# An attention and SwiGLU block on eight cores: the order of the projections at the start, and of VectorE's work in the tail

## What was changed

At the start TensorE projects its own half of keys and values first, then x's third transpose, then q. The keys' transpose comes next, and the transpose of q's first head is put between the two parts of the second half's key projection. The transpose of q's second head goes behind the first scores. Two warm-up matmuls are taken out. ScalarE, VectorE, GpSimd and the loads of Wkv and Wq follow: q's copy to SBUF is made head by head, and the keys' transpose and x's last group are evacuated between the two heads. ScalarE's split of the second Wq goes behind the evacuation of the second half's keys and values. The first keys' transpose gets another PSUM tile. In the tail VectorE's list is reordered, and the last output projection goes from behind the feed-forward's second chunk to behind its first.

```diff
@@ -171,7 +171,7 @@
 
         CONSTS, F_DMAS, F_CASTS = 6, 6, 6
 
-        AT_START, AT_X, AT_KEYS = 11, (2, 4), 2
+        AT_START, AT_X = 11, (2, 4)
 
         def item_of(n):
             if n < LAST:
@@ -251,12 +251,12 @@
         def _(sp):
             for g in range(2):
                 sp.dma_start(x_tiles(g), x_v[g]).then_inc(x_loaded[g], 16)
+            sp.dma_start(wkv_raw[:, :, :], w_kv.rearrange("(c p) n -> p c n", p=P)).then_inc(wkv_loaded, 16)
             sp.dma_start(wq_raw[0][:, :, :], wq_v[0]).then_inc(wq_loaded[0], 16)
-            sp.dma_start(wkv_raw[:, :, :], w_kv.rearrange("(c p) n -> p c n", p=P)).then_inc(wkv_loaded, 16)
             sp.wait_ge(x_loaded[1], 16)
             for g in range(2, NT // PT):
                 sp.dma_start(x_tiles(g), x_v[g]).then_inc(x_loaded[g], 16)
-            sp.wait_ge(wkv_loaded, 16)
+            sp.wait_ge(wq_loaded[0], 16)
             sp.dma_start(wq_raw[1][:, :, :], wq_v[1]).then_inc(wq_loaded[1], 16)
             for k in range(2):
                 sp.dma_start(wo_raw[k][:, :, :], wo_v[k]).then_inc(wo_loaded[k], 16)
@@ -318,9 +318,9 @@
                 x_rstds(g)
             for g in range(2, NT // PT):
                 x_rstds(g)
+            k_rsqrt(0)
             q_rsqrt(0, 0)
             q_rsqrt(0, 1)
-            k_rsqrt(0)
             pool.wait_ge(q_normed, 2)
             wq_split(1)
             k_rsqrt(1)
@@ -382,7 +382,10 @@
                 act.wait_ge(q_mm, k + 1)
                 for hd in range(1 if k else 2):
                     act.activation(q_units(q_sq, k, hd), q_units(ps, k, hd), ACT.Square).then_inc(q_squared, 1)
-                act.activation(q32[:, :], ps[:, :], ACT.Copy).then_inc(q_copied, 1)
+                    act.activation(q_units(q32, k, hd), q_units(ps, k, hd), ACT.Copy).then_inc(q_copied, 1)
+                    if k == 0 and hd == 0:
+                        kt_evac(0, ps_s[0][:, OWN:W])
+                        x_evac(3)
 
             def qt_evac(k, hd, ps):
                 act.wait_ge(qt_mm, 2 * k + hd + 1)
@@ -410,21 +413,19 @@
                 act.activation(oT[e % 2][0][:, columns(e)], ps_out[:, bank(e)], ACT.Copy).then_inc(ot_hi, 1)
 
             act.dma_start(g_col[:, :], g_norm.rearrange("(c p) -> p c", p=P), allow_slow_non_contiguous=True).then_inc(g_loaded, 16)
-            wq_split(0)
+            act.wait_ge(wkv_loaded, 16)
+            act.activation(wkv[0][:, :, :], wkv_raw[:, :, :], ACT.Copy).then_inc(wkv_hi, 1)
             act.wait_ge(g_loaded, 16)
             x_evac(0)
-            act.wait_ge(wkv_loaded, 16)
-            act.activation(wkv[0][:, :, :], wkv_raw[:, :, :], ACT.Copy).then_inc(wkv_hi, 1)
+            wq_split(0)
             x_evac(1)
+            kv_evac(0, ps_out)
+            x_evac(2)
             q_evac(0, ps_s[1])
-            x_evac(2)
-            kv_evac(0, ps_out)
             qt_evac(0, 0, ps_s[0][:, 0:OWN])
-            x_evac(3)
-            wq_split(1)
-            kt_evac(0, ps_s[1][:, 0:OWN])
             qt_evac(0, 1, ps_s[1][:, OWN:W])
             kv_evac(1, ps_aux)
+            wq_split(1)
             exps(0)
             kt_evac(1, ps_out[:, OWN:W])
             exps(1)
@@ -556,7 +557,7 @@
             def q_norm(k, hd=1):
 
                 dve.wait_ge(q_rnorm, q_step(k, hd))
-                dve.wait_ge(q_copied, k + 1)
+                dve.wait_ge(q_copied, q_step(k, hd))
                 n = NT if k else HT
                 nc.vector.tensor_tensor(q_units(q32, k, hd), q_units(q32, k, hd),
                                         q_sums(rnorm, k, hd).unsqueeze(2).broadcast_to((P, n, DH)), ALU.mult).then_inc(q_normed, 1)
@@ -629,27 +630,27 @@
                 x_norm(g)
             for g in range(2):
                 x_apply(g)
-            wq_split(0)
+            dve.wait_ge(wkv_hi, 1)
+            nc.vector.tensor_tensor(wkv[1][:, :, :], wkv_raw[:, :, :], wkv[0][:, :, :], ALU.subtract).then_inc(wkv_lo, 1)
             dve.wait_ge(g_loaded, 16)
             x_split(0)
             x_norm(2)
             x_split(1)
+            wq_split(0)
             x_norm(3)
-            dve.wait_ge(wkv_hi, 1)
-            nc.vector.tensor_tensor(wkv[1][:, :, :], wkv_raw[:, :, :], wkv[0][:, :, :], ALU.subtract).then_inc(wkv_lo, 1)
             x_apply(2)
+            k_norm_sum(0)
+            x_apply(3)
+            x_split(2)
+            k_norm(0, ps_out)
             q_norm_sum(0, 0)
-            x_apply(3)
+            kt_split(0, ps_s[0][:, OWN:W])
+            x_split(3)
+            q_norm(0, 0)
             q_norm_sum(0, 1)
-            q_norm(0, 0)
-            x_split(2)
-            k_norm_sum(0)
+            v_split(0, ps_out)
             qt_split(0, 0, ps_s[0][:, 0:OWN])
             q_norm(0, 1)
-            x_split(3)
-            k_norm(0, ps_out)
-            kt_split(0, ps_s[1][:, 0:OWN])
-            v_split(0, ps_out)
             qt_split(0, 1, ps_s[1][:, OWN:W])
             k_norm_sum(1)
             k_norm(1, ps_aux)
@@ -769,16 +770,16 @@
             out_split(2 * k - 1)
             q_norm_sum(k + 1)
             p_split(n + 2)
-            sum_unit(2 * k, 2)
+            q_norm(k + 1)
             den_inverse(2 * k - 1)
             p_split(n + 3)
+            sum_unit(2 * k, 2)
+            y_add(2 * k - 1)
             sum_unit(2 * k, 3)
-            sum_fold(2 * k)
-            y_add(2 * k - 1)
-            q_norm(k + 1)
             p_split(LAST)
             for hd in range(2):
                 qt_split(k + 1, hd, ps_aux[:, hd * OWN:(hd + 1) * OWN])
+            sum_fold(2 * k)
             p_split(LAST + 1)
             sum_half(WHOLE)
             fold_half(WHOLE)
@@ -787,12 +788,12 @@
             den_inverse(2 * k)
             p_split(LAST + 3)
             sum_half(WHOLE + 1)
-            fold_half(WHOLE + 1)
-            wo_split(k + 1)
             out_split(WHOLE)
             y_add(2 * k)
+            fold_half(WHOLE + 1)
             p_split(LAST + 4)
             den_inverse(WHOLE)
+            wo_split(k + 1)
             p_split(LAST + 5)
             sum_half(WHOLE + 2)
             fold_half(WHOLE + 2)
@@ -804,8 +805,8 @@
             sum_half(WHOLE + 3)
             fold_half(WHOLE + 3)
             out_split(WHOLE + 2)
+            den_inverse(WHOLE + 2)
             y_add(WHOLE + 1)
-            den_inverse(WHOLE + 2)
             y_add(WHOLE + 2)
             dve.wait_ge(y_added, WHOLE + SPLIT)
             rows_moments(0, rows_stats(0, 0))
@@ -815,8 +816,8 @@
             summed = rows_residual(0, centred)
             rows_moments(0, rows_stats(0, summed))
             sum_half(WHOLE + 4)
+            fold_half(WHOLE + 4)
             rows_norm(0)
-            fold_half(WHOLE + 4)
             y_add(WHOLE + 3)
             den_inverse(WHOLE + 4)
             out_split(WHOLE + 4)
@@ -1030,18 +1031,16 @@
             for g in range(2):
                 x_transpose(g)
                 warm_up(AT_X[g], ps_out[:, 0:OWN], warm)
+            kv_project(0, ps_out, range(HT))
+            x_transpose(2)
             q_project(0, ps_s[1])
-            kv_project(0, ps_out, range(PT))
-            x_transpose(2)
-            kv_project(0, ps_out, range(PT, HT))
+            x_transpose(3)
+            k_transpose(0, ps_s[0][:, OWN:W])
+            kv_project(1, ps_aux, range(PT))
             q_transpose(0, 0, ps_s[0][:, 0:OWN])
-            x_transpose(3)
-            kv_project(1, ps_aux, range(PT))
-            k_transpose(0, ps_s[1][:, 0:OWN])
+            kv_project(1, ps_aux, range(PT, HT))
+            scores(0)
             q_transpose(0, 1, ps_s[1][:, OWN:W])
-            kv_project(1, ps_aux, range(PT, HT))
-            warm_up(AT_KEYS, ps_s[0][:, OWN:W], warm)
-            scores(0)
             pe.wait_ge(qt_lo, 2)
             scores(1)
             pe.wait_ge(v_lo, 1)
@@ -1058,7 +1057,7 @@
                         q_project(k + 1, ps_aux)
                     scores(n + AHEAD)
                     if s == AT_DEN_ODD and k >= 1:
-                        pe.wait_ge(q_copied, k + 2)
+                        pe.wait_ge(q_copied, q_step(k + 1))
                         denominators(2 * k - 1)
                     if s == AT_Y_ODD and k >= 1:
                         project(2 * k - 1)
@@ -1180,7 +1179,6 @@
                     down(KO - 1)
                 if u == 0:
                     denominators(ITEMS - 1)
-                if u == 1:
                     project(ITEMS - 1)
                 if u % KO >= LAG:
                     down(u - LAG)
```

## The computation

```python
x = L0_attn_x                                   # (4, 1024, 256), float32
# attention, one key/value head for 16 query heads of 128
xn = _layernorm(x, g_norm)
q = xn @ Wq                                     # 256 -> 16 * 128
k, v = split(xn @ Wkv)                          # 256 -> 128 + 128
q = _l2norm(q * SCALE) * sqrt(SCALE)            # SCALE = 16
k = _l2norm(k) * sqrt(SCALE)
attn = softmax(einsum('bhid,bjd->bhij', q, k))
out = _layernorm(einsum('bhij,bjd->bhid', attn, v) @ Wout, g_out)
x = _layernorm(x + out)
# feed-forward with int8 weights and a scale per column
gate, up = silu(_qmatmul(x, w_gate, s_gate)), _qmatmul(x, w_up, s_up)
x = _layernorm(x + _qmatmul(gate * up, w_down, s_down))
```

## Where the time went without the edit

| | |
|---|---|
| time, median of 3 runs | 302.48 us (302.33 to 302.8) |
| the profiled execution | 301.83 us, span 299.9 us |
| spans of the 8 cores | 298.8 to 299.9 us |
| TensorE (PE) busy | 283.6 us, 95% |
| VectorE (DVE) busy | 267.0 us, 89% |
| ScalarE (ACT) busy | 189.8 us, 63% |
| GpSimd (POOL) busy | 32.6 us, 11% |
| granted TensorE clock, mean of each core | 0.992 to 0.997 |

### One profiled run, no edit

One profiled execution on the slowest core, in us unless ns is written; L12 is line 12 of the kernel. 1 busy time (PEld: TensorE's weight loads), 2 busy tenths in 40 slices (PEclk: granted clock), 3 DMA queues, 4 the chain that ended last, 5 costly groups with the idle time before them and its releaser, 6 DMA issues.

```text
span 299.9 us, 4537 instructions; the slowest of 8 cores (298.8 to 299.9 us)
## 1 busy us (share of the span) xinstructions
PE 283.6 (95%) x1699; PEld 247.1 (82%) x1699; DVE 267.0 (89%) x425; ACT 189.8 (63%) x250; POOL 32.6 (11%) x57
## 2 busy tenths in 40 slices
PE   6979999999999999999999999999989899999991
PEld 4878878887888788878887888788879798899891
DVE  3887799989997999799979997999798988889795
ACT  2467969595969596959675957594748553524560
POOL 2371200020002000200020002000200000302022
PEclk9999999999999999999999999999999999999997
DMA  5930200100020001000100010000000000000011
GB/s 149 266 76 3 65 8 1 50 22 0 0 63 9 0 3 48 22 2 0 51 20 2 0 35 2 1 0 2 1 0 2 0 2 0 3 1 0 2 35 35
DMA packets 10021, 7.37 MB, mean 25 GB/s; under 512 B 3856, under 2 KB 9488, under 8 KB 10000
## 3 DMA queue, kind: packets, MB, share of 16 engines
q1 hardware_dynamic: 9728, 7.09, 8.4%
q10 hardware_dynamic: 272, 0.00, 0.1%
HBM read 6.56 MB, written 0.52 MB: 24 GB/s over the span
## 4 chain that ended last, share of the span: by engine, by line
PE 58%; DVE 23%; issue 8%; ACT 6%; POOL 1%; DMA 1%; POOLq 0%; DVEq 0%; ACTq 0%
PE ps_out L998 18%; PE ps_s L974 15%; PE ps_aux L948 7%; DVE sum_a L583 5%; DVE acc_y L615 5%; PE ps_aux L1017 4%; PE ps_s L1096 3%; DVE p_lo L572 3%; ACT p_hi L404 2%; PE ps_aux L955 2%; ACT p L403 2%; PE ps_aux L1006 2%; DVE den L602 1%; DMA x_own<-in_L_attn_x_dram 1%; PE ps_aux L1107 1%
## 5 line engine op out<-in xcount | busy, mean ns | idle before, releaser
L403 ACT ACTIVATE p<-ps_s 128x1024 f32<-128x1024 f32 x60 | 61.8, 1030 | 44.8 <-PE ps_s L974 44.7
L572 DVE TENSOR_TENSOR p_lo<-p,p_hi 128x1024 fp32r<-128x1024 f32 x60 | 73.1, 1218 | 12.3 <-ACT p_hi L404 12.3
L404 ACT ACTIVATE p_hi<-ps_s 128x1024 fp32r<-128x1024 f32 x60 | 61.7, 1028 | 0.0
L974 PE MATMUL ps_s<-qT_lo,kT_hi 128*128 128x512 f32 (+1 forms) x152 | 54.6, 359 | 0.0
L974 PE MATMUL ps_s<-qT_hi,kT_lo 128*128 128x512 f32 (+1 forms) x152 | 54.4, 358 | 0.0
L974 PE MATMUL ps_s<-qT_hi,kT_hi 128*128 128x512 f32 (+1 forms) x152 | 54.3, 357 | 0.0
L998 PE MATMUL ps_out<-p_hi,v_lo 128*128 128x512 f32 (+1 forms) x136 | 51.9, 382 | 0.0
L998 PE MATMUL ps_out<-p_lo,v_hi 128*128 128x512 f32 (+1 forms) x136 | 50.1, 369 | 0.0
L998 PE MATMUL ps_out<-p_hi,v_hi 128*128 128x512 f32 (+1 forms) x136 | 50.0, 367 | 0.0
L974 PEld LDWEIGHTS ps_s<-qT_lo,kT_hi 128*128 128x128 f32 x152 | 28.7, 189 | 4.6
L974 PEld LDWEIGHTS ps_s<-qT_hi,kT_lo 128*128 128x128 f32 x152 | 28.7, 189 | 4.4
(11 more groups left out here) (165 smaller groups left out, 562.5 us busy)
## 6 DMA issues: line engine op xcount, KB each, us to landing
wq_raw<-in_L_attn_Wq_dram SPq DMA_DIRECT2D x8, 256.0 KB, 4.2
wo_raw<-in_L_attn_Wout_dram SPq DMA_DIRECT2D x8, 256.0 KB, 3.4
x_own<-in_L_attn_x_dram SPq DMA_DIRECT2D x2, 256.0 KB, 4.2
x_other<-in_L_attn_x_dram SPq DMA_DIRECT2D x2, 256.0 KB, 3.7
out_dram<-y SPq DMA_DIRECT2D x4, 128.0 KB, 1.7
wkv_raw<-in_L_attn_Wkv_dram SPq DMA_DIRECT2D x1, 256.0 KB, 4.8
wi_gate<-in_L_ffn_w_gate_dram SPq DMA_DIRECT2D x1, 256.0 KB, 5.1
wi_up<-in_L_ffn_w_up_dram SPq DMA_DIRECT2D x1, 256.0 KB, 5.5
```

Of the source, the lines that this page charges most:

```text
L403: act.activation(p32[n % NB][:, :], ps_s[n % 2][:, :], ACT.Exp, scale=SCALE)
L404: act.activation(p_hi[n % NB][:, :], ps_s[n % 2][:, :], ACT.Exp, scale=SCALE).then_inc(p_done, 1)
L572: nc.vector.tensor_tensor(p_lo[n % NB][:, :], p32[n % NB][:, :], p_hi[n % NB][:, :], ALU.subtract).then_inc(p_lo_done, 1)
L974: ins = pe.matmul(ps_s[n % 2][:, j * (W // per):(j + 1) * (W // per)], kT[a][:, (j0 + j) * P:(j0 + j + 1) * P], qT[k % 2][w][:, hd, q], st ...
```

## A guess before measuring

The prediction took TensorE to bound the kernel, so a delay at the start arrives at the end: 3.5 us lost there less 2.0 us from the tail is +1.5 us, 304.0 us, range 302.5 to 305.5 us.

## On the chip

Change in run time: +0.71%.

| | before | after |
|---|---|---|
| time | 302.45 us (median of 6) | 304.18 us (median of 304.01, 304.18 and 305.67) |
| ratio after / before | | 1.0071, interval 1.0043 to 1.0099: 2.1 us slower, 1.3 to 3.0 us |
| profiled execution, span | 299.9 us | 304.18 us, 302.2 us |
| spans of the 8 cores | 298.8 to 299.9 us | 299.6 to 302.2 us |

In four other executions of the changed kernel, of 320.6 to 321.97 us, two or four cores ran at a mean clock near 0.90; they are left out of every comparison here, as are one of 330.74 us and one of 333.03 us in the experiments.

The account below looks back on a forecast made before the run.

Parts of the forecast that it names:

- the start's delay: Start: the second q projection begins about 3.5 us later, through ScalarE's and GpSimd's work ahead of the second keys' transpose.
- the first scores: Start: they begin near 23.8 us instead of 24.49, about 0.7 us saved.
- the second scores: Start: they wait until q's second head is transposed, evacuated and split, 27.1 us against 25.9 before.
- what GpSimd does first: Start: GpSimd takes its part of Wq, 1.26 us, ahead of the keys' reciprocal root, 0.2 + 1.01 us.
- the first q projection: Start: q is projected 3 us later, and its norm chain runs behind that.
- TensorE's wait of 1.6 us for the first keys: Start: the reordered front removes one wait for the first keys, along with two warm-up matmuls.
- The tail: Tail: VectorE's new order and the earlier last projection together give 2.0 us back.
- a wait of 1.4 us for the added-up output: Tail: adding Y ahead of a fold and a split of Wout removes most of TensorE's 1.4 us wait for acc_y.
- the last projection and a fold: Tail: the last projection one chunk forward and the fold inside GpSimd's root give about 0.6 us more.

## Review

### Why the prediction was right, and what it missed

The prediction was 304.0 us, 1.5 us slower, and the changed kernel took 304.18 us, 2.1 us slower (1.3 to 3.0). The forecast held, though the start's delay was sized 0.4 us too small, one cost of 1.2 to 1.5 us was left out and one gain was sized 1.2 us too small. That these two nearly cancelled, and the number came out within 0.2 us, was luck.

**The main cause.** The new start makes the second q projection begin 3.9 us later, at 31.7 us instead of 27.8, and from there on TensorE has no slack in which to catch up: the next 178 us, up to the last q projection, are equal to 0.1 us in both kernels. For 2.6 of the 3.9 us it is late because the transpose of q's second head was put behind the first scores. ScalarE's list holds the evacuation of that transpose ahead of the second half's keys and values, so these lay ready from 24.4 us and were touched at 27.0 us on the slowest core, while ScalarE idled 2.9 us. GpSimd's part of the second Wq, 1.28 us, then went ahead of the keys' reciprocal root. With only that order put right in ScalarE's and VectorE's lists, the second q projection began at 29.1 us, no core's clock fell there, and the kernel took 300.45 us, 2.1 us less than before the change. The other 1.3 us of the start stayed; TensorE still waited 1.6 us for q's first head and 1.4 us for the second scores there, and no run took these apart.

**The delay of the start: right.** The prediction let the first scores start 0.7 us earlier and the second q projection 3.5 us later. The traces show 0.6 us earlier (23.3 us, mean of the cores, against 23.9) and 3.9 us later. It followed each engine's list by hand: when the transpose can issue (27.1 us for the second scores, 1.2 us later than before; measured 26.8 as the mean of the cores, 1.5 later, and 27.89 on the slowest core, whose keys' weights had landed late), what stands behind it on ScalarE, and what GpSimd does first. Durations taken from the rows before were right to 0.02 us: 0.60 for an evacuation, 1.28 and 1.01 us on GpSimd. One piece inside it was off: the first q projection was put 3 us later and began 4.2 us later (14.2 us instead of 10.0), and while TensorE's wait of 1.6 us for the first keys went, as forecast, one of 1.6 us for q's first head came in its place.

**The clock: left out.** TensorE's waits of 1.6, 1.4 and 2.6 us lie within 12 us. On five of eight cores the granted clock then fell from 1.00 to 0.50, the 1.2 GHz level, for 3.4 us, and the second keys' transposes and the second q projection took 1.2 to 1.5 us longer (the projection 4.2 to 4.6 us instead of 3.1). The prediction summed the waits as if TensorE came back from them at full speed, and a metric that takes the slowest of eight cores pays for the fall though three cores escape it. With matmuls of no use in the three waits, and every chain as late as in the change, no core's clock fell there and the kernel took 302.64 us, within 0.2% of before. The Trainium skill, TensorE: Matmul & The Clock Gate, in Part 1 on the HAM clock gate, says that a block which watches how busy the array has been switches it between 1.2 and 2.4 GHz, and that the number of matmuls that one kernel runs at the lower level at its start differs from run to run. The trace agrees with the two levels, 0.50 and 1.00, and shows a like scatter between cores that had the same waits.

**The tail: right in kind, 1.2 us too small.** The prediction took 2.0 us back: most of a wait of 1.4 us for the added-up output, and 0.6 us for the last projection and a fold. The stretch behind the last q projection shrank by 3.2 us (84.4 to 81.2), and the tail's half alone made the kernel 3.7 us faster (3.2 to 4.3). The wait of 1.4 us went, as forecast. The step that failed is what was looked at: TensorE's waits were read from 225 us on, and the reordering begins at 209 us, where the last pair's q was normalized so late that its transpose cost a wait of 1.2 us. With that normalization moved ahead, among the tail's other moves, the wait was gone, and the stretch up to that point was 1.3 us shorter. The 0.6 us, on the other hand, was about 0.3: the last projection began about 1 us earlier relative to the one before it, but the next transposes of the feed-forward still wait 0.7 us for VectorE's norm, as before.

Sum of what the traces show for a core with the fall: 3.9 for the start and about 1.3 for the clock, less 3.2 for the tail, 2.0 us, beside 2.1 us measured. With the start's half alone the kernel took 5.3 us longer than before, with the tail's half alone 3.7 us less: 1.6 us together. Not in this sum is another fall of the clock near 9 us, which came with the old start as well. Two cores had it in the trace, the slowest among them, with a mean clock of 0.982. In all three executions of the changed kernel the slowest core is at 0.982 or 0.983, as if it had both falls, and in 9 of 17 executions of the kernel before the slowest is at 0.989 to 0.991, as if it had one; so the early fall weighs on both sides of the comparison, and how much is left of it in the 2.1 us stays open.

### What to carry to other kernels

Before an instruction is moved on the engine that bounds the kernel, go through the other engines' lists for what stands behind the instruction that waits for it. Here a transpose held back by one unit of scores also held back keys that were ready, through three in-order lists, and two moved lines were worth about 4 us, the clock's share included. Count the waits of the bounding engine twice where they come close together: once as time, and once for the clock at which it comes back. And read waits over the whole stretch that a diff touches, not from the middle of it.

### What the runs showed of the hardware

With three waits of 1.6, 1.4 and 2.6 us and full work in between, TensorE's granted clock fell to 0.50 for 3.4 us, and it did so on five of eight cores in one execution and on four of eight with the start's half alone. With the longest of the three waits taken away, or with the waits filled, it fell there on none. Before the change, with one wait of 1.6 us behind the first projection and none other above 0.4 us, it had fallen on none either. Another fall, to 0.50 at 8 to 11 us, came on none to two cores of an execution, with the old start and the new. The six cores that had it in the traces had waited 1.9 to 3.4 us for the normalized x, and the other 42 at most 1.8 us; on the core with 3.4 us it lasted 6.8 us. What decides between cores with equal waits was not tried.
